# Splitting the expert weights during the expert tiles, with the experts ordered by their early load

**Profile.** How to read it: one execution, slowest core, us unless ns; L and a number is a source line. 1 busy time by engine, 2 the same in 40 slices (tenths; PEclk the granted TensorE clock), 3 DMA queues, 4 the chain that set the end, 5 groups by cost and what they waited for, 6 DMA issues and landing times. The chain is left out here.

```text
span 954.5 us, 30772 instructions
## 1 busy us (share of the span) xinstructions
PE 884.7 (93%) x9853; PEld 835.5 (88%) x9854; DVE 622.3 (65%) x1664; ACT 558.8 (59%) x1434; POOL 485.8 (51%) x710
## 2 busy tenths in 40 slices
PE   3999999999999999999924999999999999999995
PEld 1899999888988888999823999999999999999995
DVE  2577779999999998767588455555555555555553
ACT  1566666888888889766511544444454545444452
POOL 3234343667676677643144355555555555545553
PEclk9899999999999999999955999999999999999998
DMA  2736670100000001000000122223232222222232
GB/s 63 193 81 179 190 208 28 30 18 26 28 15 26 22 19 29 24 22 26 24 17 17 30 45 44 44 44 45 45 45 46 45 45 44 44 44 44 46 45 27
DMA packets 48798, 49.05 MB, mean 51 GB/s; under 512 B 14736, under 2 KB 43152, under 8 KB 48752
## 3 DMA queue, kind: packets, MB, share of 16 engines
q0 software_dynamic: 15680, 20.80, 14.1%
q1 hardware_dynamic: 33072, 27.69, 9.9%
HBM read 30.60 MB, written 17.86 MB: 51 GB/s over the span
## 5 line engine op out<-in xcount | busy, mean ns | idle before, releaser
L790 PE MATMUL bank<-region,gu_all 128*128 128x128 f16 x4686 | 278.6, 220 | 2.3 <-ACT region L957 2.3
L790 PEld LDWEIGHTS bank<-region,gu_all 128*128 x4686 | 272.8, 97 | 4.3 <-issue 2.7
L1291 DVE SCALAR_TENSOR_TENSOR region<-bank,up_gain,region 128x384 f32<-128x384 f32 x142 | 87.8, 618 | 144.6 <-ACT region L971 78.6
L586 POOL DMA_INDIRECT out_hidden<-region,row_idx x71 | 116.8, 1645 | 115.3 <-DVE region L1312 111.3
L968 ACT ACTIVATE region<-bank,gate_gain 128x384 f32<-128x384 f32 (+1 forms) x142 | 75.0, 528 | 156.4 <-PE bank L790 109.0
L812 PE MATMUL bank<-down_all,region 128*128 x1278 | 151.1, 273 | 1.9 <-DVE region L1299 1.9
L850 ACT ACTIVATE region<-bank,region 128x128 f32<-128x128 f32 x512 | 143.9, 376 | 14.4 <-DVE region L1031 12.7
L637 PEld LDWEIGHTS bank<-region 128*128 128x128 f32 x1024 | 136.2, 194 | 7.7
L637 PE MATMUL bank<-region 128*128 128x128 f32 x1024 | 136.5, 277 | 0.0
L658 PEld LDWEIGHTS bank<-region 128*128 128x128 f32 x1024 | 127.8, 192 | 9.4 <-ACT region L882 7.0
L812 PEld LDWEIGHTS bank<-down_all,region 128*128 128x128 f16 x1278 | 122.0, 98 | 15.1 <-issue 2.2
(11 more groups left out here) (190 smaller groups left out, 1296.0 us busy)
## 6 DMA issues: line engine op xcount, KB each, us to landing
gu_all<-in_gate_up SPq DMA_DIRECT2D x16, 352.0 KB
normed_tokens<-x_row SPq DMA_DIRECT2D x32, 129.0 KB, 2.4
gu_all<-in_gate_up SPq DMA_DIRECT2D x16, 256.0 KB
down_all<-in_down SPq DMA_DIRECT2D x8, 512.0 KB
out_hidden<-hidden SPq DMA_DIRECT2D x32, 128.0 KB, 2.2
region<-normed_tokens,tok_idx POOLq DMA_INDIRECT x71
out_hidden<-region,row_idx POOLq DMA_INDIRECT x71, 3.9
region<-in_emb,gathered_idx POOLq DMA_INDIRECT x64, 2.5
```

The lines of the kernel that those rows point to most:

```text
L586: eng.indirect_dma_start(out=out, out_offset=bass.IndirectOffsetOnAxis(ap=row_idx[:, at.u:at.u + 1], axis=0), in_=y_s[:, at.u, :], in_offs ...
L790: mm = eng.matmul(out, parts[c][w_part], xe_t[:, at.u, (x_part * KC + c) * P:(x_part * KC + c + 1) * P], start=(c == 0 and x_part + w_part ...
L1291: eng.scalar_tensor_tensor(out=h_s[:, half, :], in0=bank[2 * half + 1][:, 0:3 * P], scalar=up_gain[:, bass.ds(at.i, 1)], in1=silu[:, half, ...
```

**Timings so far.**

| what | value |
|---|---|
| time, median of 3 runs (lowest, highest) | 958.76 us (956.8, 958.77) |
| profiled execution: time, span | 956.59 us, 954.5 us |
| PE busy | 884.7 us, 93% |
| DVE, ACT, POOL busy | 65%, 59%, 51% |
| sequences, routing, tiles (from the timeline) | to 484 us, to 520 us, to the end |
| embedding gather (L498), issue to landing, median | 2.5 us |
| output scatter (L586), issue to landing, median | 3.9 us |

**Computes.**

```python
logits = x @ router_w.T                       # (4096 tokens, 8 experts)
probs = softmax(logits)
top_w, top_idx = top_k(probs, 2)
g = einsum('th,eih->tei', x, gate_w)          # h = 256, i = 704
u = einsum('th,eih->tei', x, up_w)
h = silu(g) * u
y = einsum('tei,ehi,te->th', h, down_w, w_te) # w_te: the two chosen weights
out = hidden + y
```

**Modification.** The weights of the two experts with the largest load over the first 24 sequences are measured in the last sequence steps, and those of the first of them are scaled and split there too (steps 31 to 33). All others are prepared beside the tiles: tiles go in groups of `SHARE` = 6, and in group j the expert of rank j+1 is scaled and split while that of rank j+2 is measured. The experts take their tiles in the order of rank. The gains that undo the scaling are kept by rank and picked for each tile on VectorE, instead of being laid out for all tiles ahead.

```diff
+EARLY = 24
+ORDER_STEP = EARLY + 3
+SHARE = EARLY * 2 * SEQ // (P * EXPERTS)
+PIECES = 6
...
+        def split_in(s):
+            return (0, 1) if s == 0 else (s + 1,) if s < PIECES - 1 else ()
+        def run_tiles(step, eng, experts):
...
+            of = group(0)
+            for s in range(SHARE):
+                tile(s, of, s)
+            with eng.Fori(1, EXPERTS - 2) as j:
+                of = experts(j + 1, j + 2)
+                for s in range(SHARE):
+                    step(*(At(j * (SHARE // 2) + s // 2, s % 2).plus(d) for d in (-1, 0, 1, 2)), of, s)
...
 # gpsimd, sequences
-                if split is not None:
-                    second_weights(split, 0)
...
+                if tail is not None and tail >= 4:
+                    for n in range(2 * (tail - 4), 2 * (tail - 4) + 2):
+                        second_weights(0, early_expert[0], n)
 # gpsimd, tiles
                 if at is not None and after is not None:
                     fetch(after)
+                if prep is not None:
+                    for n in split_in(s):
+                        second_weights(*prep, n)
                 if prev is not None:
                     scatter(prev)
 # tensor, tiles
+            def experts(r, measured):
+                eng.wait_ge(w_lo, PIECES * r)
+                return r, measured
...
+                if prep is not None and prep[1] is not None and s == 3:
+                    eng.wait_ge(e_diag, prep[1] + 1)
+                    eng.wait_ge(ones_rd, prep[1] + 1)
+                    exponents_over(bank[5][:, 0:2 * P])
 # scalar, tiles: one step
                     act.then_inc(silu_sb, 1)
+                    if half == 0 and prep is not None:
+                        for n in split_in(s):
+                            scale_piece(*prep, n)
...
                     eng.copy(h_hi[:, half, :], h_s[:, half, :]).then_inc(hi_sb, 1)
+                if prep is not None:
+                    for n in split_in(s):
+                        first_part(*prep, n)
 # vector, sequences
+                if tail == 0:
+                    order_experts()
...
+                if tail in range(1, 7):
+                    measure(early_expert[(tail - 1) // 3], 2 * ((tail - 1) % 3))
 # vector, tiles: one step
                 if at is not None:
                     slot_weight(at)
+                    eng.wait_ge(gains_sb, at.i + 1)
                     product(at, 0)
+                if prep is not None and s < 3:
+                    measure(prep[1], 2 * s)
+                    measure(prep[1], 2 * s + 1)
+                if at is not None:
                     product(at, 1)
                 if prev is not None:
                     result(prev)
+                if nxt is not None:
+                    tile_gains(nxt)
...
+                if prep is not None and s == 2:
+                    exponents_of(prep[0])
+                if prep is not None and s == 4:
+                    scale_of(prep[0], bank[5][:, 0:2 * P])
```

More of the change, by code:

```diff
@@ L173, in build @@
         weight_scale = sb("weight_scale", [P, 2])
-        exponents = sb("exponents", [P, EXPERTS, 2])
+        gains = sb("gains", [P, EXPERTS, 3])
+        down_gain = sb("down_gain", [P, 1])
+        tile_gain = sb("tile_gain", [P, 2, 3])
+        gain_parts = sb("gain_parts", [P, 3, EXPERTS])
+        key = sb("key", [P, EXPERTS])
+        larger = sb("larger", [P, EXPERTS, EXPERTS])
+        rank = sb("rank", [P, EXPERTS])
+        placed = sb("placed", [P, EXPERTS, EXPERTS])
+        by_rank = sb("by_rank", [P, EXPERTS, EXPERTS])
+        order_f = sb("order_f", [P, EXPERTS])
+        order_of = sb("order_of", [1, EXPERTS], I32)
+        bounds = sb("bounds", [P, EXPERTS + 1])
+        exponent_diag = sb("exponent_diag", [P, 2, P], BF16)
         tok_s = sb("tok_s", [P, SEQS], I32)
@@ L246, in build @@
         half_f, place_f, empty = part(TILES), part(TILES), part(TILES)
-        ends, ends2, starts = part(EXPERTS), part(EXPERTS), part(EXPERTS)
-        cmp_f = part(TILES, EXPERTS)
+        ends, starts = part(EXPERTS), part(EXPERTS)
+        past_end = part(TILES, EXPERTS + 1)
+        of_rank = part(TILES, EXPERTS)
+        of_expert = part(TILES, EXPERTS)
         exp_f = part(TILES)
[L250 to L253, removed]
         late = used[0]
@@ L362, in straight @@
                 for i in range(first, last):
[L363 to L370, removed]
@@ L372, in run_sequences @@
-            straight(-2, 4)
[L373 to L384, removed]
+                    step(*(sequence(i + d) for d in (2, 1, 0, -1, -2)), i - ORDER_STEP if i >= ORDER_STEP else None)
@@ new lines, in run_sequences, with weight_piece @@
+            straight(-2, 4)
+            with eng.Fori(2, (EARLY + 2) // 2) as k:
+                for u in range(2):
+                    step(*(At(k, u).plus(d) for d in (2, 1, 0, -1, -2)), None)
+            straight(EARLY + 2, SEQS + 2)
+        def weight_piece(e, n):
+            u, j = n // 3, n % 3
+            if j < 2:
+                return scaled[:, slice(*UNITS[j])], gu_s[:, e, u, slice(*UNITS[j])], gu_part(e, u, j, 0), gu_part(e, u, j, 1)
+            return scaled[:, 2 * UNIT:], down_s[:, e, u, :], down_part(e, u, 0), down_part(e, u, 1)
@@ L386, in tile_at, with expert_at @@
         def tile_at(t):
             return At(t // 2, t % 2) if 0 <= t < TILES else None
[L389 to L393, removed]
+        def expert_at(eng, r):
+            return eng.value_load(order_of[0:1, bass.ds(r, 1)], min_val=0, max_val=EXPERTS - 1)
+        def split_in(s):
+            return (0, 1) if s == 0 else (s + 1,) if s < PIECES - 1 else ()
@@ new lines, in run_tiles, with tile, group @@
+        def run_tiles(step, eng, experts):
+            def tile(t, *prep):
+                step(*(tile_at(t + d) for d in (-1, 0, 1, 2)), *prep)
+            def group(j):
+                return experts(j + 1 if j + 1 < EXPERTS else None, j + 2 if j + 2 < EXPERTS else None)
+            of = group(0)
[5 more added lines that the diff above has]
+                    step(*(At(j * (SHARE // 2) + s // 2, s % 2).plus(d) for d in (-1, 0, 1, 2)), of, s)
+            of = group(EXPERTS - 2)
+            for s in range(SHARE):
+                tile(SHARE * (EXPERTS - 2) + s, of, s)
+            first = SHARE * (EXPERTS - 1)
+            tile(first, None, 0)
+            tile(first + 1, None, 1)
+            with eng.Fori(first // 2 + 1, (TILES - 3) // 2) as k:
@@ L394, in run_tiles @@
                 for u in range(2):
-                    step(*(At(k, u).plus(d) for d in (-1, 0, 1, 2)))
+                    step(*(At(k, u).plus(d) for d in (-1, 0, 1, 2)), None, None)
             for t in range(2 * ((TILES - 3) // 2), TILES + 1):
-                step(*(tile_at(t + d) for d in (-1, 0, 1, 2)))
+                tile(t, None, None)
         @block.sync
@@ L501, in gather, with second_weights, step @@
                     ).then_inc(emb_in[at.u], 16)
-            def second_weights(at, j):
-                whole, hi, lo = weight_units(at)[j]
-                waits_apart(eng, (hashed, 5), (w_hi, 3 * at.i + j + 1))
+            def second_weights(r, e, n):
+                whole, _, hi, lo = weight_piece(e, n)
+                waits_apart(eng, (hashed, 5), (w_hi, PIECES * r + n + 1))
                 eng.tensor_tensor(lo, whole, hi, ALU.subtract).then_inc(w_lo, 1)
-            def step(early, front, mid, back, chosen, measured, split):
+            early_expert = []
+            def step(early, front, mid, back, chosen, tail):
                 if early is not None:
@@ L597, in _, with step @@
             eng.wait_ge(zero_out, 16)
-            def step(prev, at, nxt, after):
+            def experts(r, measured):
+                return (r, expert_at(eng, r)) if r is not None else None
+            def step(prev, at, nxt, after, prep, s):
                 if at is not None and after is not None:
                     fetch(after)
+                if prep is not None:
+                    for n in split_in(s):
+                        second_weights(*prep, n)
                 if prev is not None:
                     scatter(prev)
-            run_tiles(step, eng)
+            run_tiles(step, eng, experts)
         @block.tensor
@@ L660, in weigh_values, with exponents_over @@
                 mm.then_inc(av_ps, 1)
+            def exponents_over(out):
+                eng.matmul(out, onesb[:, :], exponent_diag[:, :, :].rearrange("p a b -> p (a b)"),
+                           start=True, stop=True).then_inc(ones_ps, 1)
             def turn(dst, src, done):
@@ L674, in step @@
                     turn(OB, attn, attnT_ps)
[L675 to L679, removed]
+                if tail in (0, 4):
+                    eng.wait_ge(v_sb, mid.i + 1)
+                    if tail == 0:
+                        eng.wait_ge(counted, EARLY)
+                        eng.matmul(VB[:, D:D + EXPERTS], onesb[:, :], cum_h[:, EARLY, :], start=True, stop=True).then_inc(ones_ps, 1)
```

(113 more changed lines are left out.)

137 lines of the change are left out of this document (58 added, 79 removed).

**Forecast.** The prediction took TensorE to set the pace of both long stages, with GpSimd tight in the tiles. From 958.8 us it took 12 us gained in the sequences and added 20 us lost in the tiles: about 966 us, range 948 to 982.

**After the run.** Slower: a run takes 3.3% more time than it did.

The changed kernel takes 987.79 us (median of 4 runs, 986.03 to 989.55) against 957.87 us before, measured beside it: a ratio of 1.0327, with a 95% interval of 1.0306 to 1.0347. It is 30 us slower. The forecast was 966 us, with a range that ended at 982 us.

A forecast was written before the change was run, and what follows sets the result against it.

The forecast's parts named there:

- Slower, because GpSimd is the tight engine in the tiles: Tiles: a 1.52 us subtraction makes GpSimd's 4.7 us step 6.2, longer than TensorE's 5.91; chance of slower 0.63.
- The tiles lose 20 us: Tile stage: late gathers cost a group 2.8 us, and seven groups 20 us.
- The pair of subtractions in a group's first step as the dearest part: Tiles, s = 0: the double subtraction waits for ScalarE's casts, delays the next gather and stalls TensorE 1.6 us.
- The sequences gain 12 us: Sequences: removing weight work gives back about 20 us, the last seven steps take 8 us, leaving about 12 us.
- routing changes by less than 1 us: Routing, between sequences and tiles: its time was to change by less than 1 us.
- VectorE's short operations held by the subtraction, another 10 us or more: Tiles: if the subtraction also holds up VectorE's short operations, another 10 us or more are lost; no separate chance given.
- The other side, faster because the 0.8 us ahead of each indirect transfer run beside the subtraction: Tiles: nothing arrives late, the sequences' gain stands, 947 us; chance of faster 0.33.

**Why the prediction was right about the direction and wrong about the size.**

The main cause of the measured outcome is GpSimd's time in the tile stage. It takes each step's token gather, the subtraction of a weight piece and the output scatter in program order, and with the subtraction this cycle is longer than TensorE's 5.91 us, so the tokens come late. Leaving the subtraction out for a copy of 0.5 us, with all else kept, took the changed kernel from 987.8 to 955.7 us, and filling the time saved with an unrelated small computation (1.3 us with its wait) took it to 992.5 us.

- **Slower, because GpSimd is the tight engine in the tiles: right.** TensorE waited 27.3 us for gathered tokens, against 6.1 us before, 21 us more.
- **The tiles lose 20 us: this is the step that failed, it was 40 us.** The forecast gave a group of six tiles 2.8 us: 1.6 us of waiting behind the pair of subtractions in its first step, and 0.3 us in each of the next four. Four full groups took 42.7, 39.5, 39.8 and 41.6 us where six steps of before take 35.5: 4 to 7 us. Added up from TensorE's rows, the 42 steps from 526 to 813 us took 39 us over 42 times 5.91. Six waits behind a pair make 13.5 us of it (seven were forecast at 11.2). The other steps, put at 0.3 x 4 x 7 = 8.4 us, cost 15.9: 7.5 us of nine other waits for gathers, up to 1.64 us long, and 8.4 us of small delays that no row of the waits names, most of them in steps whose gather was only just in time. The rest had no term in the forecast. Behind four of the waits the granted clock fell and the narrowing matmuls ran near 1.2 GHz, 5.7 us in all. And the step with the exponents' matmul lost 3.7 us over the groups: in that step of each group TensorE narrowed 0.5 to 1.0 us after the turn of the tokens, where it is 0.22 us in the kernel before. With GpSimd's time cut, the stage took 442.1 us instead of 476.0, 34 of the 40 us less, so most of these losses too hang on GpSimd; 6 us stayed.
- **The pair of subtractions in a group's first step as the dearest part: only where the loss is seen.** The waits two steps behind it measured 2.06 to 2.77 us (forecast 1.6). The forecast let a gather land 2.5 us after its start, which was the median of the embedding gather; this one landed after 2.86 to 2.88 us in four of these waits and after 3.5 to 3.6 in the two longest. But with the pieces dealt out one to a step the kernel still took 983.6 us, 4 us less. The forecast's own sum held the reason, a cycle of 6.2 us against 5.91; on the chip it was 6.3 to 6.7 us in such steps and 8.3 us in one of most groups, since GpSimd also waits for ScalarE's cast, which comes after TensorE's narrowing. As read from the rows, and not tested by a run of its own, the lateness runs in a ring: late tokens delay the narrowing, this the cast, this the subtraction, and that the next gather.
- **The sequences gain 12 us: 8 us.** Without the weight work TensorE was 17 us ahead at 420 us (forecast 20), and 10.4 us ahead at the routing. The step that missed was "routing changes by less than 1 us": VectorE reached the counts 3.6 us after their matmul, since it still measured the second expert and was held by GpSimd's subtractions; 7.6 us were left at the first tile.
- **VectorE's short operations held by the subtraction, another 10 us or more: they are held, but it costs nothing here.** The operation that makes a slot's weight took 1.41 us instead of 0.22, and the kernel with it moved to ScalarE took 988.0 us. With GpSimd's time filled by computation that does not hold VectorE (the operation took 0.22 us throughout), the loss was back in full, 992.5 us. With the subtraction moved behind the scatter the same holding fell where TensorE needed VectorE, one operation stood for 4.31 us, and the kernel took 1008.7 us. The Trainium skill, "SBUF — State Buffer", section "Who interferes with whom", says that a VectorE instruction with two SBUF inputs contends with a GpSimd instruction that reads SBUF, over a shared port pair that it calls an exclusive lock. The trace agrees on the end of that operation: 656.78 + 4.31 = 661.09, and the subtractions ended at 661.07. It does not agree for the small power computation that filled GpSimd's time in the run of 992.5 us: that reads SBUF too and ran from 663.32 to 664.37, and a VectorE operation with two SBUF inputs passed inside it, at 663.64, in its usual 0.42 us.
- **The other side, faster because the 0.8 us ahead of each indirect transfer run beside the subtraction: no.** After a subtraction the scatter starts 0.80 us behind its index copy, in every step looked at. The forecast's sum, 958.8 - 12 + 20, comes to 966.8 and not 966, which changes nothing. The time given for this other side, 947 us, lay outside the forecast's own range, which began at 948 us.

Neither VectorE's measuring (986.95 us with it cut to two columns) nor the six-step loop body (955.56 us when put into the kernel before) is a cause. What stays open is where the last 3 us of the tile stage come from that are left when all three engines' weight work is cut, and why a turn that begins just as its tokens land is followed by a narrowing that starts 0.24 us later than otherwise.

**What to carry to other kernels.**

Before work is moved beside a stage, add up the cycle of each engine that takes it, with the fixed times ahead of its indirect transfers, and not its busy share: GpSimd was 51% busy, yet a cycle of 4.7 us had no room for another 1.5 us beside a TensorE step of 5.91 us, and it also had to wait for ScalarE within the step. An engine that issues the prefetches should not be given work that waits for the same step's results ahead of them. When such an engine falls behind, price more than the waits themselves: here 21 us of waits came with 19 us of other losses, and moving the work to another place in the order changed which engine was late, not that one was.

**What the runs showed of the hardware.**

- A VectorE operation on one column, 0.22 us alone, stood for up to 4.31 us beside GpSimd's scatter and subtractions. With GpSimd's copies of 0.5 us in their place it took 0.26 us in the mean and 0.42 us at most, and with a power on four columns and the copy it took 0.22 us every time.
- GpSimd's power on 128x4 elements took 1.05 us, two thirds of a subtraction on 128x768 (1.65 us).
- Behind four waits of TensorE of 2.06 to 2.77 us the granted clock fell to 0.55 to 0.62, and the narrowing matmuls took 3.5 to 3.6 us instead of 2.13. Behind two waits of 2.07 and 2.08 us (to 656.97 and 696.45 us) it stayed at 1.00, and they took 2.13 us.
- The gather of 128 token rows landed 2.86 to 2.88 us after its start behind four of TensorE's waits of about 2 us; the gathers of the embedding took 2.5 us from issue to landing in the median.
